# Two chained attention blocks over 64 sequences: a new order of the loop's products and a pipeline fill with the context loads split

## What was changed

The loop body of every engine is put in another order, with other PSUM banks. On TensorE the two halves of `weigh_cross` now stand together and so do `v1` and `v0`; the turning of the heads (`oT1`, `oT0`) moves one turn earlier for its sequence, `v1` and the last cross scores (`xs2`, `xs3`) too; the shifts by the row maxima (`less_maxima`) are now single calls among other products. The table `tasks` below is TensorE's order. The products themselves and their number are the same. In the fill, the context loads leave ScalarE's queue: SyncE issues half of them behind the first sequence's inputs, and the rest with the first weights behind the second sequence's inputs; the other weights come behind the third's, and the work on the memory tokens moves from the turn of the second sequence to that of the third.

```diff
         tasks = (
-            ("oT1", 7, 0, (oT1_ready,)),
-            ("xs2", 0, 3, (z2_masked,)),
-            ("xs3", 3, 3, (z3_masked,)),
-            ("oT0", 6, 0, (oT0_ready,)),
-            ("v1", 1, 1, (v1_kept,)),
-            ("max0", 2, 1, (max0_ready,)),
-            ("max1", 3, 1, (max1_ready,)),
+            ("max2", 1, 1, (max2_ready,)),
+            ("max3", 4, 1, (max3_ready,)),
             ("out", 6, 0, (x1_ready,)),
+            ("max0", 1, 1, (max0_ready,)),
+            ("max1", 2, 1, (max1_ready,)),
             ("qkv", 4, 4, (rests_ready,)),
             ("u", 0, 3, (u_kept,)),
-            ("max2", 1, 1, (max2_ready,)),
-            ("max3", 3, 1, (max3_ready,)),
-            ("score0", 2, 1, (probs0_ready,)),
-            ("score1", 5, 1, (probs1_ready,)),
-            ("xnT", 1, 2, (xnT_ready,)),
-            ("hnT", 6, 0, (hnT_ready,)),
+            ("score2", 3, 1, (probs2_ready,)),
+            ("score3", 5, 1, (probs3_ready,)),
+            ("hnT", 7, 0, (hnT_ready,)),
+            ("pv", 1, 3, (c0_ready,)),
             ("shift", 0, 1, (shift_ready,)),
-            ("pv", 3, 3, (c0_ready,)),
-            ("q0", 4, 2, (q0_rotated,)),
-            ("q1", 1, 2, (q1_rotated,)),
-            ("gate", 6, 0, (gate_ready,)),
-            ("c0T", 3, 3, (c0T_ready,)),
-            ("k0", 0, 2, (k0_rotated,)),
-            ("k1", 3, 2, (k1_rotated,)),
-            ("wo", 4, 3, (r_ready,)),
-            ("lin", 7, 0, (sT_ready,)),
-            ("score2", 1, 1, (probs2_ready,)),
-            ("score3", 0, 1, (probs3_ready,)),
-            ("xs0", 4, 4, (z0_masked,)),
+            ("xnT", 4, 2, (xnT_ready,)),
+            ("gate", 7, 0, (gate_ready,)),
+            ("c0T", 2, 3, (c0T_ready,)),
+            ("q1", 4, 2, (q1_rotated,)),
+            ("k1", 0, 2, (k1_rotated,)),
+            ("q0", 1, 2, (q0_rotated,)),
+            ("wo", 2, 3, (r_ready,)),
+            ("k0", 3, 2, (k0_rotated,)),
+            ("score0", 0, 1, (probs0_ready,)),
+            ("score1", 4, 1, (probs1_ready,)),
+            ("pv2", 1, 1, (o2_ready,)),
+            ("xs0", 2, 4, (z0_masked,)),
             ("xs1", 5, 4, (z1_masked,)),
-            ("pv1", 3, 1, (o1_ready,)),
-            ("pv3", 0, 1, (o3_ready,)),
-            ("pv2", 1, 1, (o2_ready,)),
+            ("lin", 6, 0, (sT_ready,)),
+            ("pv3", 3, 1, (o3_ready,)),
+            ("pv1", 1, 1, (o1_ready,)),
+            ("pv0", 0, 1, (o0_ready,)),
             ("down", 7, 0, (out_ready,)),
-            ("pv0", 2, 1, (o0_ready,)),
-            ("v0", 4, 2, (v0_kept,)),
+            ("oT1", 6, 1, (oT1_ready,)),
+            ("xs2", 4, 4, (z2_masked,)),
+            ("xs3", 3, 4, (z3_masked,)),
+            ("oT0", 7, 1, (oT0_ready,)),
+            ("v1", 5, 2, (v1_kept,)),
+            ("v0", 0, 2, (v0_kept,)),
         )
...
-        early_loads = [(stage2[:], c_tables), (wmem[:], to_mem_tokens_w), (wqkv[:], to_qkv_w),
+        early_loads = [(stage2[:], c_tables), (rope[:], c_rope), (wmem[:], to_mem_tokens_w), (wqkv[:], to_qkv_w),
                        (pm_sb[:].rearrange("n (h d) -> n h d", h=H), persist_mem.rearrange("h n d -> n h d"))]
         weight_loads = [
-            (rope[:], c_rope), (stage[:], c_select), (wout[:], to_out_w.rearrange("(c p) n -> p c n", p=128)), (w1[:], ff_w1),
+            (stage[:], c_select), (wout[:], to_out_w.rearrange("(c p) n -> p c n", p=128)), (w1[:], ff_w1),
             (w2[:, 0:2, :], ff_w2[0:256, :].rearrange("(c p) n -> p c n", p=128)), (w2[0:FROWS[2], 2, :], ff_w2[256:DFF, :]),
         ]
...
+            def context_loads(*chunks):
+                for k in chunks:
+                    for half in range(2):
+                        tokens = chunk[k]
+                        n = min(tokens.stop, S2 - HALF * half) - tokens.start
+                        lo = HALF * half + tokens.start
+                        sp.dma_start(ctx_all[B * half:B * (half + 1), tokens.start:tokens.start + n, :],
+                                     ctx_in[:, lo:lo + n, :]).then_inc(ctx_all_in[k], 16)
+
+            def first_weights():
+                for dst, src in early_loads:
+                    sp.dma_start(dst, src).then_inc(early_in, 16)
 
...
+                    if first(seq[4]):
+                        context_loads(0, 1)
                 if first(seq[3]):
+                    context_loads(2, 3)
+                    first_weights()
+                if first(seq[2]):
                     other_weights()
                 if seq[4] is not None:
...
-            for k, tokens in enumerate(chunk):
-                for half in range(2):
-                    n = min(tokens.stop, S2 - HALF * half) - tokens.start
-                    lo = HALF * half + tokens.start
-                    act.dma_start(ctx_all[B * half:B * (half + 1), tokens.start:tokens.start + n, :],
-                                  ctx_in[:, lo:lo + n, :]).then_inc(ctx_all_in[k], 16)
...
                     if first(seq[4]):
                         sum_tokens(0)
                         sum_tokens(1)
-                        sum_tokens(2)
-                        context_totals()
...
+                    masked(2).then_inc(z2_masked, 1)
                     masked(3).then_inc(z3_masked, 1)
-                    masked(2).then_inc(z2_masked, 1)
                     if first(seq[4]):
+                        sum_tokens(2)
+                        context_totals()
...
                     last.then_inc(pv_filled, 1)
-                if seq[2] is not None:
+                if seq[1] is not None:
+                    free(pe, "shift", n, 1)
+                    pe.wait_ge(mt_ready, done[2])
+                    mm(at("shift")[0:2 * H, 0:S], mt[:].rearrange("i p h -> i (p h)"), ident_b[:]).then_inc(shift_filled, 1)
+                if seq[2] is not None:
+                    free(pe, "xnT", n, 2)
+                    pe.wait_ge(xn_ready, done[3])
+                    nc.tensor.transpose(at("xnT")[:, 0:S], xn[:], ident[:]).then_inc(xnT_filled, 1)
                     if first(seq[2]):
-                        pe.wait_ge(w_in, WEIGHTS_IN)
-                    free(pe, "q0", n, 2)
-                    pe.wait_ge(xnT_ready, done[3])
-                    project_turned("q0").then_inc(q0_filled, 1)
-                    free(pe, "q1", n, 2)
-                    project_turned("q1").then_inc(q1_filled, 1)
+                        pooled_tokens()
+                        memory_tokens()
...
                         last = mm(at("down")[:, 0:D], sT[0:FROWS[i], i, :], w2[0:FROWS[i], i, :], start=i == 0, stop=i == FCH - 1)
                     last.then_inc(down_filled, 1)
                 if seq[1] is not None:
-                    free(pe, "pv0", n, 1)
-                    pe.wait_ge(probs0_ready, done[2])
-                    weigh(0).then_inc(pv0_filled, 1)
+                    free(pe, "oT1", n, 1)
+                    pe.wait_ge(o3_ready, done[2])
+                    turn_heads(1).then_inc(oT1_filled, 1)
+                if seq[4] is not None:
+                    free(pe, "xs2", n, 4)
+                    free(pe, "xs3", n, 4)
+                    cross_scores(2, 3).then_inc(xs23_filled, 1)
+                if seq[1] is not None:
+                    free(pe, "oT0", n, 1)
+                    pe.wait_ge(o0_ready, done[2])
+                    turn_heads(0).then_inc(oT0_filled, 1)
                 if seq[2] is not None:
                     if first(seq[2]):
                         pe.wait_ge(wv_lo_ready, 1)
+                    free(pe, "v1", n, 2)
+                    pe.wait_ge(xnT_lo_ready, done[3])
+                    project("v1").then_inc(v1_filled, 1)
                     free(pe, "v0", n, 2)
-                    pe.wait_ge(xnT_lo_ready, done[3])
                     project("v0").then_inc(v0_filled, 1)
```

More of the change, by code:

```diff
@@ L238, in build @@
         pv0_filled = sem("pv0_filled")
+        pv1_filled = sem("pv1_filled")
         pv2_filled = sem("pv2_filled")
@@ L423, in body @@
                     sp.dma_start(qk_dram.rearrange("t p s -> p t s"), qk_parts[:, :, 0:S + S2].bitcast(F32)).then_inc(parts_out, 16)
[L424 to L434, removed]
                     sp.wait_ge(parts_out, done[5] * 16)
@@ L440, in body @@
                 if seq[2] is not None:
+                    sp.wait_ge(k1_rotated, done[3])
+                    passed(sp, sp_passed)
+                    for odd in range(2):
+                        sp.dma_start(rs[odd::2, 2 * BANK:4 * BANK], rb[1 - odd::2, 2 * BANK:4 * BANK]).then_inc(swapped1_in, 16)
                     sp.wait_ge(k0_rotated, done[3])
@@ L444, in body @@
                         sp.dma_start(rs[odd::2, 0 * BANK:2 * BANK], rb[1 - odd::2, 0 * BANK:2 * BANK]).then_inc(swapped0_in, 16)
-                    sp.wait_ge(k1_rotated, done[3])
+                    if first(seq[2]):
+                        sp.wait_ge(setup_act, 4)
+                        sp.dma_start(memv_dram, memv[:]).then_inc(memv_stored, 16)
```

(72 more changed lines are left out.)

278 lines of the change are left out of this document (122 added, 156 removed).

## What the kernel has to compute

```python
# block 0, for every sequence
q, k, v = split(query @ Wq + bq), split(ctx @ Wk + bk), split(ctx @ Wv + bv)
scores = q @ k.T / sqrt(8)
scores = 0.5 * (scores * mask) + 0.5 * scores
attn = softmax(clip(scores, -50, 50))
y = layernorm(query + (attn @ v) @ Wo + bo) * gamma + beta
# block 1
pooled = rms_norm(ctx.mean(axis=1), mem_pool_norm_w)      # over all 77 context tokens
mem_tok = pooled @ to_mem_tokens_w                        # its k and v are extra keys and values
q, k, v = split(rms_norm(y, attn_norm_w) @ to_qkv_w)
q, k = rope(q), rope(k)
o = softmax(masked(q @ [k_mem, k_persist, k].T / 8)) @ [v_mem, v_persist, v]
x1 = y + o @ to_out_w
a, g = split(rms_norm(x1, ff_norm_w) @ ff_w1 + ff_b1)
out = x1 + (silu(g) * a) @ ff_w2 + ff_b2
```

## Baseline

| what | before |
|---|---|
| time, median of three runs | 1447.67 us (1446.22 to 1450.34) |
| the profiled execution: its time, its span | 1446.12 us, 1444.3 us |
| busy TensorE / VectorE / ScalarE / GpSimd | 96% / 78% / 56% / 57% |
| TensorE busy from 0 to 90 us, in seven windows of 10 us and one of 20 | 0, 2.33, 0, 6.11, 6.15, 5.17, 9.44, 16.09 us |
| TensorE busy, 1400 to 1420 and 1420 to 1444 us | 18.45 and 13.65 us |
| waits of TensorE over 3 us | qk_stack 14.4, first constants 11.4, inputs 7.7 (2 waits), sT 4.7 (2), u 3.2 (2) |

### Profiler output for the unedited kernel

How to read it: one execution, slowest core, us unless ns; L and a number is a source line. 1 busy time by engine, 2 the same in 40 slices (tenths; PEclk the granted TensorE clock), 3 DMA queues, 4 the chain that set the end, 5 groups by cost and what they waited for, 6 DMA issues and landing times.

```text
span 1444.3 us, 54163 instructions
## 1 busy us (share of the span) xinstructions
PE 1386.1 (96%) x20771; PEld 1208.2 (84%) x20771; DVE 1122.5 (78%) x3025; ACT 802.8 (56%) x1933; POOL 820.2 (57%) x1169
## 2 busy tenths in 40 slices
PE   1699999999999999999999999999999999999996
PEld 1478888888888888888888888888888888888885
DVE  3468888888887888888888788888888878888873
ACT  0345556555556555655555655565555565556543
POOL 1256566556556656655655665665565566566553
PEclk9989999999999999999999999999999999999999
DMA  7223222222322322222232232222223223222210
GB/s 195 67 97 111 94 78 100 101 71 100 103 82 87 108 96 76 100 101 71 100 103 79 90 109 100 72 100 101 71 100 103 80 89 109 96 76 100 101 41 31
DMA packets 106145, 133.13 MB, mean 92 GB/s; under 512 B 16309, under 2 KB 88522, under 8 KB 105994
## 3 DMA queue, kind: packets, MB, share of 16 engines
q1 hardware_dynamic: 104778, 128.45, 26.6%
q10 hardware_dynamic: 1344, 4.36, 1.1%
HBM read 41.04 MB, written 24.61 MB: 45 GB/s over the span
## 4 chain that ended last, share of the span: by engine, by line
PE 95%; DMA 2%; DVE 1%; ACT 1%; issue 0%; POOL 0%; SPq 0%; POOLq 0%; ACTq 0%; DVEq 0%
PE psum L914 16%; PE psum L950 11%; PE psum L963 9%; PE psum L1009 9%; PE psum L977 6%; PE psum L927 5%; PE psum L970 5%; PE psum L956 4%; PE psum L1119 4%; PE psum L921 4%; PE psum L907 3%; PE psum L1056 3%; PE psum L941 3%; PE psum L909 2%; PE psum L908 2%; PE psum L934 2%
## 5 line engine op out<-in xcount | busy, mean ns | idle before, releaser
L914 PE MATMUL psum<-xnT,wqkv 128*128 128x128 f32 x2048 | 251.4, 276 | 0.2 <-ACT xnT L549 0.2
L914 PEld LDWEIGHTS psum<-xnT,wqkv 128*128 128x128 f32 x2048 | 240.8, 193 | 0.3 <-issue 0.3
L734 DVE TENSOR_TENSOR z<-psum,wT 77x512 f32<-77x512 f32 x256 | 164.3, 682 | 87.0 <-PE psum L921 77.2
L493 POOL TENSOR_TENSOR ug<-tanh_gate,half_gate 128x384 f32<-128x384 f32 x64 | 64.0, 1000 | 271.3 <-ACT half_gate L602 271.3
L611 ACT ACTIVATE probs<-psum 81x512 f32<-81x512 f32 x256 | 138.1, 591 | 125.6 <-PE psum L956 125.6
L729 DVE TENSOR_TENSOR ra<-psum,rope 128x512 f32<-128x512 f32 x256 | 175.4, 685 | 27.5 <-PE psum L914 22.8
L608 ACT ACTIVATE z<-z 77x512 f32<-77x512 f32 x256 | 150.9, 624 | 79.2 <-POOL z L483 79.2
L483 POOL TENSOR_SCALAR z<-z 77x512 f32<-77x512 f32 x256 | 153.5, 615 | 72.0 <-DVE z L734 71.9
L950 PE MATMUL psum<-qT,kall 64*81 64x64 f32 x4096 | 177.1, 236 | 1.2 <-DVE rb L729 0.6
L950 PEld LDWEIGHTS psum<-qT,kall 64*81 64x81 f32 x4096 | 159.4, 149 | 19.3 <-issue 13.2
L729 DVE TENSOR_TENSOR rb<-psum,rope 128x512 f32<-128x512 f32 x256 | 173.9, 679 | 0.0
(11 more groups left out here) (137 smaller groups left out, 2708.5 us busy)
## 6 DMA issues: line engine op xcount, KB each, us to landing
rs<-rb SPq DMA_DIRECT2D x256, 256.0 KB, 2.4
qk_dram<-qk_parts SPq DMA_DIRECT2D x64, 307.5 KB, 4.2
qk_stack<-qk_dram SPq DMA_DIRECT2D x256, 76.9 KB
seq_in<-in SPq DMA_DIRECT2D x64, 166.5 KB
out<-out_sb SPq DMA_DIRECT2D x64, 64.0 KB, 1.6
maskT<-in SPq DMA_DIRECT2D x64, 38.5 KB
vall<-memv_dram SPq DMA_DIRECT2D x128, 4.0 KB, 3.2
ctx_all<-in ACTq DMA_DIRECT2D x5, 320.0 KB, 10.3
```

The costliest lines, as they stand in the source:

```text
L734: return V.tensor_tensor(z0[:, 4 * t:4 * t + 4, :], at(f"xs{t}")[0:S2, :].rearrange("k (h q) -> k h q", h=4), wT[:].unsqueeze(1).broadcast ...
L914: last = mm(at(name)[:, S * n:S * (n + 1)], wqkv[:, lo + 128 * n:lo + 128 * (n + 1)], xnT[:])
```

## A guess before measuring

TensorE was taken to set the loop's time, busy for all 200 us of the window, at 21.24 us a turn. From 1447.7 us, 6 (loop), 7 (fill) and 2 (drain) were subtracted: 1433 us, range 1412 to 1449.

## Timing with the edit

New time over old: 0.9969, so close to no change.

The changed kernel takes 1441.94 us (median of 20 runs, 1440.34 to 1443.41), the kernel before 1446.10 (20 runs). The ratio is 0.9969, 95% interval 0.9962 to 0.9976: 4.2 us faster. The forecast was 14.7 less, counted from the 1447.67 us of the first three runs of the kernel before.

What follows compares the result with a forecast made beforehand.

Steps and rivals of the forecast that it cites:

- the fill: Start of the kernel: first inputs about 9 us less, first DRAM trip 3 less, part given back, 7 us kept.
- the loop: Full loop, bound by TensorE: 0.1 us less a turn, 6 us in all, if no new wait appears.
- the drain: End of the kernel: it loses the turning of heads from its last turn, perhaps 2 us.
- what is given back: Fill: weights and memory tokens come later and stand before the third sequence, so 7 us of the gains are kept.
- earlier inputs: Fill: with half the context behind them, the first inputs, landing after 13.7 us, come about 9 us sooner.
- the shorter trip to DRAM: Fill: the first trip to DRAM, 8.7 us beside the bulk of the context, takes about 3 us less.
- no new wait appeared: Loop: the 6 us gain assumes no new wait, held likely because VectorE is free for a fifth of the loop.
- the pricing of the edges: TensorE's loop: the change wins only passing costs between kinds of product; a group of three costs about 0.19 us.
- Joining `v1` and `v0`: TensorE's loop: putting the two value projections together saves about 0.19 us of group edges once a turn.
- Joining the two halves of the cross weighting: TensorE's loop: the joined halves save little by themselves; no size given.
- The parted shifts: TensorE's loop: two more short groups of bf16 shifts among float32 products cost an estimated 0.05 us each.
- The other side: Loop: split shifts and tighter distances cost TensorE 0.3 us a turn, 19 in all, giving 1458; chance of slower 0.15.

## Looking back

### Why the prediction was wrong in size: what the fill gives back, and the prices in the loop

**The main cause.** The gain of 4.2 us comes from the loads of the fill, and the new order takes back most of what they bring to it. With the changed kernel's loads put back as they were, the first product with `wout` starts at 111.69 us in place of 99.40, and the kernel takes 0.4% more than the one before (1456.2 against 1449.6 us, measured in one series). So the loads bring 12.3 us in the new order, and the new order by itself (with the memory tokens a turn later) makes the fill 10.2 us longer than the 101.48 us before; 2.1 us remain. The loop adds 1.3 us over 60 turns and the drain 0.4.

**Sides and size.** The prediction said faster, 1433 us with a range of 1412 to 1449. The measured 1441.9 is faster and lies in the range, but the gain is 4.2 us where 14.7 were forecast. The profiled spans differ by 3.8 us, of which the fill has 2.1 (7 forecast), the loop 1.3 (6) and the drain 0.4 (2).

**The fill: the step that failed is what is given back, 5 us forecast and 12.2 measured.** The prediction took 9 us for earlier inputs and 3 for the shorter trip to DRAM, and kept 7 of these 12. Both gains came: the input load went from 13.71 to 4.28 us, the first trip from 8.68 to 4.30, and the first cross scores start 14.3 us earlier, at 18.36 in place of 32.67. But the first product with `wout` starts only 2.1 us earlier. In between, the third sequence's inputs are even 19.8 us ahead, since the memory tokens no longer stand in the second turn; then the memory tokens stand in front of the third sequence (the prediction named them, with 5 us for all that is given back), and 12.5 of these go (first q and k projections at 57.71 in place of 65.03 us); the stretch from those projections to the first product with `wout` takes 41.7 in place of 36.4 us, another 5.2, for which the prediction had no term. With the old loads the same two places cost the new order 10.2 us. There TensorE waits 5.38 us for the second sequence's trip to DRAM and makes the memory tokens after it, where before it made them during the trip, and the first q and k projections start 5.5 us later; the other 4.7 arise behind them. That the loads gain 12.3 us in the new order, near the 12 of the prediction, is luck: in the old order the same loads gain 4.6.

**Waits and clock in that stretch.** Of its 5.2 us more, 2.9 are waits of TensorE (7.6 in place of 4.7 us; the longest, 3.18, is for VectorE's table casts and masking) and 2.3 are products that take longer. The granted clock was 0.50 (1.2 GHz) from about 75 to 88 us before, and from about 69 to 72 and 76 to 89 us with the change. With idle products in the pauses it stayed at 1.00 (2.4 GHz) and the stretch took 35.8 us, so holding the clock is worth 5.9 us there. But most of what its fall costs was there before too: by an estimate from the busy times of TensorE 4.9 us before, 7.3 with the change. With the casts moved behind the masking, the wait went mostly to the next GpSimd sum, and the first product with `wout` came 1.0 us earlier. No run gave the waits of this stretch back as they were, so which part of the new order causes them stays open.

**Loads and order don't add up.** The same new loads in the old order bring the first product with `wout` from 101.48 only to 96.92 us. There the product of the context means stands in the second turn, and TensorE waits 11.09 us for weights that were issued late. In the new order that product has moved behind the second sequence's work, which hides the late weights. With the new loads the two kernels have spans of 1440.3 (old order) and 1440.5 us (new order): as far as these executions show, the change of order is worth nothing in sum once the loads are in. Their medians against the kernel before, 0.9982 (0.9966 to 0.9999) and 0.9969 (0.9962 to 0.9976), do not tell them apart either. The old order with the new loads scatters more, from 1441.5 to 1447.3 us in eight executions against 1440.3 to 1443.4 in twenty of the changed kernel; why was not tried.

**The loop: 6 us forecast, 1.3 measured.** The right part is that no new wait appeared: TensorE was busy for all 200 us of the window from 200 to 400 us, and a turn went from 21.24 to 21.22 us. (The 1.3 us over 60 turns are no more than two executions of one loop differ by: the kernel with the casts moved took 1275.2 us for them, the changed kernel 1273.1. The median turn differs by 0.02 us.) The step that failed is the pricing of the edges, the time lost where one kind of product follows another. Three terms of the sum were mis-sized and one was missing. Joining `v1` and `v0` was put at 0.19 us a turn and gave 0.10, since only one of the two groups had the dear edge towards the bf16 products, and that edge stays. The other group's last product, at 714.45 us before, keeps the turning of the heads waiting 0.24 us, no longer than a value product:

```profile
714.45 0.40 PE L909 MATMUL psum<-wv_hi,xnT_lo 128*128 128x512 f32 x1
714.69 0.60 PE L970 MATMUL psum<-cross_w,o 128*128 128x128 f32 x4
```

Joining the two halves of the cross weighing was to save little and saved 0.144. The parted shifts, put at 0.10, cost 0.117 in the projections and the feed-forward products around them (0.070 and 0.047). Missing was the group of row maxima, products with 64 rows, that left its place between the cross weighings for one between the products with `wout` and those of q, k and v, both of 128 rows: those two take 0.094 and 0.101 us more a turn. A product with w2 next to others of its kind saved 0.088. The savings of 0.333 and the costs of 0.312 nearly cancel.

**What the order buys besides edges is time for the other engines.** With those maxima put back between the cross weighings, the edges gave back what the sum of starts said (0.093 and 0.101 saved, 0.138 paid), and yet a turn took 22.05 us, because VectorE got them later and TensorE then waited for `hn` and for the restacked queries and keys. With the value projections parted by the turning of the heads, parting them cost 0.05 us, and 0.19 more went into a wait for ScalarE's exponentials: 21.47 us a turn.

**The edge between tilings.** In the changed kernel a group of four bf16 shifts of 128 rows keeps the next product waiting 0.220 us (a projection) or 0.258 us (`lin`) where that is a full 128-row product, and 0.315 or 0.316 us where it is one on a part of the array (the 64-row scores, the weighing of the values into 64 columns). The Trainium skill, "TensorEngine Tiling (Array Packing)", "Key Properties", says that changing the tiling mode drains TensorE. The trace agrees as far as it goes, with 0.06 to 0.10 us more here where the part of the array changes; it doesn't show a drain as such, and no run took the type of the operands apart from the tiling.

**The drain.** 2 us were forecast for the turning of the heads moved out of the last turn, and 0.4 came. The work that moved was not removed; it only stands at the end of one turn in place of the start of the next. In these last 68 us TensorE waits 1.2 us less (11.5 in place of 12.7), but its products take 0.8 us longer at a mean granted clock of 0.93 in place of 0.97.

**The other side.** The way in which the kernel would have become slower, 0.3 us a turn from split shifts and tighter distances, did not come: the shifts cost 0.117, and the distances held. They are narrow, though, as the two parted orders show, with 0.25 and 0.83 us a turn.

### What to carry to other kernels

Price a new order of a full engine group by group, from start to start, with both edges of each group that moves; a group that leaves one pair of neighbours for another changes the edges at both places, and the savings and costs here were more than ten times their sum. Price a fill by what is in flight: ask for every wait what the engine does meanwhile, since set-up work that hid behind a round trip to DRAM costs its full length once it stands behind it. Try the loads and the order apart, because each one's worth depended on the other (4.6 or 12.3 us).

### What the runs showed of the hardware

- With the change TensorE's clock fell after pauses of 1.55 and 3.18 us in the fill, and was at 1.2 GHz for most of the next 20 us (from about 69 to 72 and 76 to 89 us); 36 idle products put into the pauses held it at 2.4 GHz and brought the fill's end 6.1 us forward, though later a wait of 0.86 us was followed by granted clocks of 0.74 and 0.83 and 2.5 us of a turn were lost.
- Early in the fill the granted clock reads 1.00, but the three products of q, k and v start 0.59 and 0.35 us apart at 39.95 us, exactly as at 76.34 us, where it reads 0.50 (76 to 78 us). In the kernel before, 16 records of the q and k projections take 3.20 us from 65.03 us on and the next 16 take 1.79, from 68.34, both at a reading of 1.00. In these traces the column reads too high before its first change, and the distances of products tell the level.
- The first sequence's inputs (205 KB in two loads), from the issue of the second on, took 13.71 us beside the context's loads of another queue and 4.28 us when issued ahead of them.
